# Weighted sums of an attention layer moved to the end of TensorE's step, with three buffers of weights

### What is the reference?

```python
def _transformer_conv(h, src, dst, edge_attr, Wq, bq, Wk, bk, Wv, bv, We):
    q = h @ Wq.T + bq
    k = h @ Wk.T + bk
    v = h @ Wv.T + bv
    e = edge_attr @ We.T
    kj = k[src] + e
    alpha = jnp.sum(q[dst] * kj, axis=-1) / jnp.sqrt(jnp.asarray(MEM, h.dtype))
    amax = jax.ops.segment_max(alpha, dst, num_segments=N)
    alpha = jnp.exp(alpha - amax[dst])
    asum = jax.ops.segment_sum(alpha, dst, num_segments=N)
    alpha = alpha / (asum[dst] + 1e-16)
    out_e = (v[src] + e) * alpha[:, None]
    return jax.ops.segment_sum(out_e, dst, num_segments=N)

# layer 0
rel_t = jnp.abs(last_update[src] - t)
time_feat = jnp.cos(rel_t[:, None] * time_w[None, :] + time_b[None, :])
edge_attr = jnp.concatenate([msg, time_feat], axis=-1)
h = x @ Wx.T + bx
m = _transformer_conv(h, src, dst, edge_attr, Wq, bq, Wk, bk, Wv, bv, We)
h = h + jnp.tanh(h @ A.T + m + b_ac)
x = _layernorm(x + jnp.tanh(h))
# layer 1
edge_new = _mlp(jnp.concatenate([x[src], x[dst]], axis=-1), We1, be1, We2, be2)
agg = jax.ops.segment_sum(edge_new, dst, num_segments=N)
x = _layernorm(x + x + _mlp(jnp.concatenate([x, agg], axis=-1), Wn1, bn1, Wn2, bn2))
```

### What does the change do?

TensorE's step becomes `turn_top`, `spread_top`, `scores` of the next chunk, `turn` of the chunk after that, and then, at the end, `sums` of the chunk before. The weights `prob` get three buffers (two of them are memory of `qk`, which is free by then), so that `belows` of a chunk waits for the sums of two chunks before. VectorE's addition is split: `fades` scales the accumulator for the chunk before, and `add` adds the sums of the chunk two before, ahead of it.

```diff
--- before.py
+++ after.py
@@ -461,9 +461,12 @@
             top = sb("top", [P, W], ctx=ctx)
             rise = sb("rise", [P, W], ctx=ctx)
             fade = sb("fade", [P, W], ctx=ctx)
-            prob = sb("prob", [P, J, W], ctx=ctx)
+            prob_0 = sb("prob", [P, J * W], ctx=ctx)
             qT = [sb(f"qT{k}", [P, G], ctx=ctx) for k in range(2)]
-            qk = [sb(f"qk{k}", [P, 2, G], ctx=ctx) for k in range(2)]
+            qk_flat = [sb(f"qk{k}", [P, 2 * G], ctx=ctx) for k in range(2)]
+            qk = [flat[:, :].rearrange("p (k g) -> p k g", k=2) for flat in qk_flat]
+
+            probs = [flat[:, 0:J * W].rearrange("p (j w) -> p j w", w=W) for flat in (prob_0, *qk_flat)]
 
             p_turn = [ctx.enter_context(nc.psum_tensor(f"p_turn{k}", [P, 512], F32)) for k in range(4)]
 
@@ -551,6 +554,9 @@
 
                         return (c[0] + base) * SLOTS + c[1]
 
+                    def prob_of(c):
+                        return probs[c[1] % 2 if c[1] < SLOTS - 1 else 2]
+
                     @block.sync
                     def _(e):
                         def store_qk(g, k):
@@ -690,6 +696,7 @@
 
                         def sums(c):
                             u = c[1]
+                            prob = prob_of(c)
                             n = count(c)
                             e.wait_ge(prob_done, val(e, n + 1))
                             again(e, added, val(e, n))
@@ -700,14 +707,14 @@
                             mm.then_inc(sum_full, 1)
 
                         def step(c):
-                            if not is_last(c):
-                                turn(shift(c, 1))
                             turn_top(c)
-                            if not is_first(c):
-                                sums(shift(c, -1))
                             spread_top(c)
                             if not is_last(c):
                                 scores(shift(c, 1))
+                                if not is_last(shift(c, 1)):
+                                    turn(shift(c, 2))
+                            if not is_first(c):
+                                sums(shift(c, -1))
 
 
                         def make_q(g, k):
@@ -730,6 +737,7 @@
                             e.wait_ge(k2_done, NG)
                         turn((0, 0))
                         scores((0, 0))
+                        turn((0, 1))
                         chunks(e, step)
                         sums((TURNS - 1, SLOTS - 1))
 
@@ -871,9 +880,13 @@
 
                         def pick_start(c):
                             if c[1] == 0 and not is_first(c):
+                                starts["two before"] = pick(e, number(shift(c, -2)))
                                 starts["before"] = pick(e, number(shift(c, -1)))
                             elif not is_first(c):
+                                starts["two before"] = starts["before"]
                                 starts["before"] = starts["now"]
+                            else:
+                                starts["before"] = None
                             starts["now"] = pick(e, number(c))
 
                         def belows(c):
@@ -890,18 +903,23 @@
 
                             e.tensor_tensor(level, top[:, :], p_qbk, ALU.subtract).then_inc(level_done, 1)
                             e.tensor_tensor(rise[:, :], before, top[:, :], ALU.subtract).then_inc(rise_done, 1)
-                            again(e, sum_full, n0)
+
+                            again(e, sum_full, val(e, n - 1))
                             e.wait_ge(level_done, n1)
-                            e.tensor_tensor(prob[:, :, :], score[:, :, :], level.unsqueeze(1).broadcast_to([P, J, W]),
+                            e.tensor_tensor(prob_of(c)[:, :, :], score[:, :, :], level.unsqueeze(1).broadcast_to([P, J, W]),
                                             ALU.subtract).then_inc(below_done, 1)
 
-                        def add(c, start):
+                        def fades(c, start):
                             n = count(c)
                             n0, n1 = val(e, n), val(e, n + 1)
                             here = acc[:, :, bass.ds(start, W)]
                             again(e, added, n0)
                             e.wait_ge(fade_done, n1)
                             e.tensor_tensor(here, here, fade[:, :].unsqueeze(1).broadcast_to([P, 2, W]), ALU.mult).then_inc(faded, 1)
+
+                        def add(c, start):
+                            n1 = val(e, count(c) + 1)
+                            here = acc[:, :, bass.ds(start, W)]
                             e.wait_ge(faded, n1)
                             e.wait_ge(sum_full, n1)
                             e.tensor_tensor(here, here, p_sum[:, :, :], ALU.add).then_inc(added, 1)
@@ -918,7 +936,9 @@
                             if not is_last(c) and not is_last(shift(c, 1)):
                                 phases(shift(c, 2))
                             if not is_first(c):
-                                add(shift(c, -1), starts["before"])
+                                if not is_first(shift(c, -1)):
+                                    add(shift(c, -2), starts["two before"])
+                                fades(shift(c, -1), starts["before"])
                             belows(c)
                             if not is_last(c):
                                 masks(shift(c, 1))
@@ -941,6 +961,8 @@
                         others((0, 0))
                         masks((0, 0))
                         chunks(e, step)
+                        add((TURNS - 1, SLOTS - 2), starts["before"])
+                        fades((TURNS - 1, SLOTS - 1), starts["now"])
                         add((TURNS - 1, SLOTS - 1), starts["now"])
 
             layer0_round(0)
```

### What does the profiler show before the change?

How to read it: one execution, slowest core, us unless ns; L and a number is a source line. 1 busy time by engine, 2 the same in 40 slices (tenths; PEclk the granted TensorE clock), 3 DMA queues, 4 the chain that set the end, 5 groups by cost and what they waited for, 6 DMA issues and landing times. The chain is left out here.

```text
span 5885.1 us, 82810 instructions
## 1 busy us (share of the span) xinstructions
PE 4137.8 (70%) x24167; PEld 3813.7 (65%) x24167; DVE 2248.7 (38%) x5558; ACT 1740.5 (30%) x2766; POOL 3020.7 (51%) x3202
## 2 busy tenths in 40 slices
PE   5677676767676766666767647777777777777778
PEld 2566666666666666666667446667666666666666
DVE  2444444444444444444445512222222222222223
ACT  2343343333333333333334411111111111111113
POOL 4344444444444454444443266666666666666661
PEclk7777777777777777776778855555555555555556
DMA  4222222222222222222221321111111111111111
GB/s 123 51 50 47 47 50 47 47 46 47 46 46 46 48 50 46 46 45 47 46 46 39 90 54 48 47 47 47 48 47 47 47 47 47 48 47 47 47 48 32
DMA packets 398442, 292.85 MB, mean 50 GB/s; under 512 B 266467, under 2 KB 341755, under 8 KB 398300
## 3 DMA queue, kind: packets, MB, share of 16 engines
q0 software_dynamic: 100032, 205.87, 14.4%
q1 hardware_dynamic: 289948, 81.55, 6.4%
q10 hardware_dynamic: 8386, 4.57, 0.3%
HBM read 271.33 MB, written 20.32 MB: 50 GB/s over the span
## 5 line engine op out<-in xcount | busy, mean ns | idle before, releaser
L635 POOL DMA_INDIRECT he<-h_table,src_i x1563 | 1483.4, 949 | 1663.8 <-PE p_sum L699 1122.1
L1372 POOL DMA_INDIRECT msg<-p_table,src x1563 | 1474.5, 943 | 901.9 <-issue 448.0
L1412 PE MATMUL p_sum<-hot,msg 128*128 128x80 f32 x3136 | 737.2, 416 | 249.3 <-issue 248.2
L1412 PEld LDWEIGHTS p_sum<-hot,msg 128*128 128x128 f32 x3136 | 707.6, 330 | 235.2 <-issue 234.7
L1400 PE MATMUL p_edge<-r_win,hotT 80*128 80x128 f32 x3136 | 743.5, 431 | 108.0 <-ACT hotT L1441 71.8
L1441 ACT ACTIVATE hotT<-p_hot 80x512 f32<-80x512 bf16 x392 | 215.5, 589 | 1991.4 <-DMA qk_table<-qk 1249.0
L1400 PEld LDWEIGHTS p_edge<-r_win,hotT 80*128 80x128 f32 x3136 | 684.2, 330 | 147.4 <-ACT hotT L1441 90.5
L756 ACT ACTIVATE heT<-p_turn 128x512 f32<-128x512 f32 x588 | 322.1, 596 | 1165.0 <-remote 1008.7
L684 PE MATMUL p_small<-ident,top_j 128*80 128x128 f32 x196 | 73.9, 377 | 719.1 <-DVE top_j L860 452.9
L697 PE MATMUL p_sum<-prob,he 128*128 128x80 f32 x3136 | 575.7, 362 | 2.6 <-ACT prob L764 2.6
L676 PEld LDWEIGHTS p_score<-qk_win,heT 128*128 128x128 f32 x3136 | 561.5, 241 | 23.8 <-issue 23.8
(11 more groups left out here) (178 smaller groups left out, 4921.9 us busy)
## 6 DMA issues: line engine op xcount, KB each, us to landing
feat<-in_edge_attr_dram SPq DMA_DIRECT2D x196, 128.0 KB
he<-h_table,src_i POOLq DMA_INDIRECT x1563
msg<-p_table,src POOLq DMA_INDIRECT x1563
qk_win<-qk_table SPq DMA_DIRECT2D x196, 40.0 KB
qk_two<-qk_table SPq DMA_DIRECT2D x392, 20.0 KB
r_win<-r_table SPq DMA_DIRECT2D x196, 40.0 KB
qk_table<-qk SPq DMA_DIRECT2D x13, 512.0 KB
h_table<-h_rows ACTq DMA_DIRECT2D x13, 258.0 KB, 4.0
```

What stands on the lines that cost most here:

```text
L635: e.indirect_dma_start(out=he[u][:, j, 0:ROW], out_offset=None, in_=h_table[:, :], in_offset=bass.IndirectOffsetOnAxis(ap=src_i[u][:, j:j ...
L1372: e.indirect_dma_start(out=msg[u][:, j, :], out_offset=None, in_=p_table[:, :], in_offset=bass.IndirectOffsetOnAxis(ap=src_i[u][:, j:j + 1 ...
L1412: e.matmul(p_sum[:, 0, :], msg[u][:, j, :], hot[u][:, j, :], start=(j == 0), stop=(j == J - 1))
```

### What were the times without the change?

| what | value |
|---|---|
| median of 3 runs | 5900.19 us (5888.79 to 5925.69) |
| the profiled execution's own time, and its span | 5886.97 us, 5885.1 us |
| busy share of the span: PE, weight loads, DVE, ACT, POOL | 70%, 65%, 38%, 30%, 51% |
| stretch 1000 to 1600 us (layer 0): PE busy, granted TensorE clock | 417.31 us, 0.72 |
| stretch 3400 to 5885 us (layer 1): PE busy, granted TensorE clock | 1825.09 us, 0.51 |
| 1504 to 1506 us and 1510 to 1512 us: granted clock | 0.50 and 1.00 |

### What was expected?

Layer 0's ring through TensorE, VectorE and ScalarE was taken to bound each 16.1 us step. Most of 3.7 us less 1.7 us nets 1.7 to 2 us by 196 steps, 330 to 390 us: 5560 us, 8 in 10 between 5290 and 5930.

### What happened to the run time?

The kernel now needs 4.7% less time.

The changed kernel takes 5619.39 us (median of 8 runs, 5614.66 to 5625.74), the kernel before 5900.41 us in the same comparison (8 runs): a ratio of 0.9527, 95% interval 0.9508 to 0.9545, or 281 us less. The profiled execution has a span of 5629.9 us.

The account below looks back on a forecast made before the run.

Parts of the forecast that it names:

- the ring of maximum, spread, scores and mask: Layer 0, once per chunk through TensorE, VectorE and ScalarE: 16.1 us a step, about 4 us of it for unneeded sums.
- The idle 3.7 us ahead of the turned maximum: TensorE's wait per layer 0 step before turning a maximum, as the scores' mask ends last; most of it should go.
- 1.7 us for the diagonal: Layer 0, the cost in return: TensorE now waits for the diagonal that the spread needs, about 1.7 us a step.
- Its two terms: Layer 0: most of 3.7 us a step gained, about 1.7 us for the diagonal lost; net 1.7 to 2 us.
- the granted clock stays at 1.00 longer: With less idling the clock may stay at 1.00 longer, shortening sums and scores further; no size given.
- The risk that was named: Layer 0: unnamed late signals during gathers (113 mask waits, 631 us, up to 9.0 us) may hit turned maximum and spread.
- The prediction's way to a slower kernel: Layer 0: unnamed 3.7 us delay stays, holding up everything; diagonal's 1.7 us added 196 times, about 6230 us; chance of slower 0.22.

### Why was the prediction right in its time and wrong in its reason?

**The main cause.** Layer 0 became shorter because the change moved which work waits for the end of GpSimd's gathers, not because it took TensorE's sums out of a ring that they burdened. TensorE posts signals to the other engines when scores, a maximum or sums are done. While a burst of eight gathers runs they are seen late, most of them only when the burst ends; in the changed kernel the mask of the scores runs a median of 11.7 us after the first gather. Before the change such a late signal hit the mask (113 waits, 631.0 us in 168 steps) and also the turned maximum (97 waits, 457.1 us), and all sums, which let the next gathers begin, stood behind the mask and the maximum. In half of the steps both were late, 18.6 us on average; in a quarter neither was, 12.1 us; all together took 16.0 us. After it, the maximum is turned 1.0 us ahead of the first gather (median) and has no unnamed wait left, the mask is late in nearly every step, and mask and sums run side by side once the gathers end: 14.7 us. What shows it: with TensorE's order as it was and one added wait, which holds the gathers back until the scores are posted, the kernel took 5601.8 us against 5619.4 us for the change; and with seven eighths of layer 0's gathers left out from the second pass on, the kernel took 4421.4 us with the old order and 4823.2 us with the changed one.

**The step that failed.** The prediction said that the ring of maximum, spread, scores and mask pays about 4 us a step for sums that nothing in it needs. The trace had the sums between the turned maximum and its spread, and the diagonal for the spread ready long before they ended; that reading was right, the price was not. The idle 3.7 us ahead of the turned maximum, which the prediction meant to take away, was mostly the late mask's: 5.1 us in the steps with a late mask, 1.0 us in the others. With the gathers held back it fell to 0.6 us, the sums still in the ring. With most gathers left out it was 0.6 us too, and the old order had a step of 8.3 us with TensorE busy for 93% of it (1203 of 1300 us), as the sums fill the time in which VectorE makes the diagonal and the time features. The changed order had 10.4 us there, as TensorE waits 1.5 us for the diagonal and 0.8 us for the features.

**The sum.** The prediction took away most of 3.7 us a step and put back 1.7 us for the diagonal, 330 to 390 us in all, and forecast 5560 us, with a range of 5290 to 5930 us that held the 5619.4 us measured. Its two terms came out near: the idle time ahead of the turned maximum fell by 3.6 us, the wait for the diagonal is 1.5 us, of which 0.2 us was there before. Left out was that more of the sums would fall into the gathers' time: TensorE's idle time inside them rose from 0.8 to 1.9 us a step. With the small waits, idle time fell by 1.1 us a step and busy time by 0.2 us, and the step by 1.3 us. Layer 0 took 248 us less in the profiled executions, the kernel 281 us less between the medians. That the time fell into the range is in part luck: the sums do run beside the mask, as forecast, but what they run beside is a wait for the gathers, and the idle time that this put into them, missing from the sum, happened to be small enough for the range.

**The clock.** The prediction held it possible that the granted clock stays at 1.00 longer. It rose from 0.74 to 0.78 in layer 0. It was 1.00 with the old order and most gathers left out, where TensorE has no long idle time. There TensorE was busy 7.7 us a step, against 10.9 us in the kernel before (2132.73 us over 195 steps), for the same matmuls; so 3.2 us of the fall from 16.0 to 8.3 us is time in matmuls, and the rest is idle time. The clock rose where the idle time fell; no run separates its share of the change's gain.

**The risk that was named.** The prediction saw unnamed late signals, 631 us of waits of the mask, in the time of the gathers, and feared that the gathers would now start just ahead of the turned maximum and that such a signal would hit it and the spread. It had overlooked that the maximum was being hit already, and the change ended that: the gathers begin 1.0 us behind the turned maximum (median of 168 steps), and VectorE sees it after 0.9 us. The lag sets in later in the gathers, where the scores' signals are, and the mask's wait grew from 3.8 to 5.7 us a step. It cost less because the sums no longer stand behind the mask. The prediction's way to a slower kernel, the late signal with everything behind it, is near to what the buffers and the later addition did alone, under the old order: 6921.0 us, since the sums then wait for an addition that waits for the turned maximum.

**The parts belong together.** The new order alone took 6003.6 us in one run, the buffers with the later addition alone 6921.0 us. Of the change's parts, only both together gain.

### What carries over to other kernels?

Before moving work off a ring, ask what the idle time ahead of it really waits for: a wait whose releaser the trace can't name, with two engines freed at nearly the same instant, pointed here to something outside the ring, the gathers. Look for it at every signal of the ring, not at the largest one alone. Compare when such waits end with when the transfers end. If a transfer's start can be moved within its slack, try that first: one wait in GpSimd's queue was worth as much here as the new order, three buffers and a split addition.

### What did the runs show of the hardware?

- In a burst of eight indirect gathers (128 rows of 516 bytes each) TensorE's signals are seen late. In the changed kernel the mask that waits for the scores runs a median of 11.7 us after the burst began, and ScalarE's copies come free with it. With one gather per chunk no such lag is left; with ten the mask runs at 14.5 us and the step grows by 2.7 us. Where in the chip the lag arises was not tried and stays open; the profile names no releaser.
- TensorE's matmuls slow down in the last part of such a burst, in some kernels. In the changed kernel one in a group without waits then starts every 1.4 us in the step shown. Counted from the first gather, the first gap of over 0.3 us comes after 44 to 61 matmuls in the four kernels that have such gaps (before, changed, two gathers more, gathers held back), though anywhere from 5.6 to 11.5 us. With the new order alone and with the buffers alone, with the same eight gathers, there is no such gap; TensorE starts a median of 31 and 33.5 matmuls there in the first 11.5 us, against 49 to 55 in the four others. What sets this stays open.
- The lag of the signals begins some way into the burst. With the new order alone, a maximum whose turn began 3.3 us after the first gather was seen 0.5 us later; with the buffers alone, one that began after 4.7 us was seen 7.0 us later.
- TensorE's recorded ends say little here: in the changed kernel the scores were recorded as over at 1510.41 us and seen at 1518.27. The Trainium skill, "Perfetto Trace Analysis", section "Tensor Engine Instruction (MATMUL, LD_WEIGHTS)", says that these ends are estimated and that a signal goes out only once PSUM has acknowledged the write; the 7.9 us between the two are compatible with that, but no run shows whether the matmuls ended late or their signal went out late.
- The Trainium skill, "SBUF — State Buffer", section "Who interferes with whom", says: "DMA never contends with a compute engine." The runs do not show whether SBUF is where TensorE is held up. Taken as a rule for planning it would have misled here: with seven eighths of the gathers left out, the step fell from 16.0 to 8.3 us in the old order and from 14.7 to 10.4 us in the new one, the higher clock included.
